# Step orders by pass, a second sum bank, and sums of squares given by ScalarE, in a graph network kernel

## The chip, the cores and the metric

The kernel runs on one core of one Trainium2 chip. The metric is the device time of one execution of the program in microseconds (us). In the text PE is TensorE, ACT is ScalarE, DVE is VectorE, POOL is GpSimd and SP is SyncE, which issues most of the transfers.

## What is computed

Four graph network blocks are applied to 50,000 nodes with 128 features each, and after each of them the block's output is added to its input and normalised over the features. 25,000 edges, sorted by target node, carry the messages. Cut to what matters:

```
x = layernorm(x + L0(x))     # attention over edges, 4 heads: softmax over a target's edges, gate, norm, leak
x = layernorm(x + L1(x))     # relu(W x[src] * weight), running max over a target's edges, relu(W [x, max])
x = layernorm(x + L2(x))     # messages added over a target's edges, then a GRU cell with tanh gates
x = layernorm(x + L3(x))     # two graph attention layers, each: softmax, weighted sum, y = x + sum,
                             # (y - mean) / sqrt(var + eps) * gamma + beta

def layernorm(x): m = mean(x); v = var(x); return (x - m) / sqrt(v + 1e-5)
```

A node without edges sees no message, so its block is a plain dense function of its own row. Centring is folded into the weights, so what is left of a layer norm is: the mean of the squares of a row, minus half a power of it, and a product.

## The kernel before

**Units.** All work goes by units of 512 rows, held as four tiles of 128 rows. There are 98 dense units for each of five dense layers (L0, L1, L2, L30 and L31, the last two for the two attention layers of block 3): each reads 512 nodes, applies the function of a node without edges, and stores them to the next layer's table. There are 49 edge units for each edge pass: `a0` and `b0` (block 0: logits, then messages), `e1`, `e2`, `a3.0`, `b3.0`, `a3.1` and `b3.1`. Between an a-pass and its b-pass a short softmax stage runs (`s0`, `s3.0`, `s3.1`). An edge pass's results go to rows of their own behind the nodes' rows, and the last pass scatters its rows into the output.

**Ticks.** `make_plan` lays all of it out on 657 ticks. An edge unit `u` of a pass has steps `k`, one tick after another; in a0, b0, e1 and e2 a new unit begins every second tick, in the other passes every tick. A dense unit begins in 75% to 100% of the ticks of an edge pass, depending on the pass. Dense unit `gd` that begins in tick t has its rows turned (transposed on PE, copied by ACT to `xT`) in t ("turn"), its first matmuls in t+1 ("first"), a second turn or a fold in t+2 ("turn_v", "fold"; in L2 "mix"), and in t+3 the last matmul into a bank of PSUM ("sum"), ACT's square of it into `xo`, DVE's sum of the squares along each row (`rowsum`, a TENSOR_REDUCE), the root, and DVE's product into `xo` (the "tail"), which SP stores. An edge unit ends in the same way, with `eo` (`kept` in b3.1) for `xo` and its own tail.

**What sets the order.** Each engine runs its own fixed list of instructions and waits on semaphores. The list of a tick is written out by hand, once for each engine and the same in all passes: on PE it is sum, edge steps 4 to 8, first, edge steps 2 and 3, turn_v, turn, edge steps 0 and 1:

```
for t in range(NT):
    if t - 3 in started:
        dense_sum(started[t - 3])
    edge_steps(t, (4, 5, 6, 7, 8))
    if t - 1 in started:
        dense_first(started[t - 1])
    edge_steps(t, (2, 3))
...
```

**The root** (Ln and Exp on ACT, `tails`) is given by POOL instead (`roots`, line 551 on) in ticks in which ACT holds the tanh table, which are those of e2 and of L2. POOL also issues the gathers of source rows into `kept`, four for each edge unit.

**Banks.** PSUM has eight banks, and `bank_for(b, freed_by)` makes PE wait until the bank's last reader is done. Every dense sum goes to bank 4, so the sum of unit gd waits for the tail of unit gd - 1. Bank 5 serves e2's first turn (`kept`), its gate z and step 3 in turn, bank 6 e2's second turn (`exd`), `hn` and the unit's sum.

**The steps that the prediction speaks of.** b3.0 on DVE: step 0 is L1733 and L1739 (the two products that make `ew`), step 1 the scan L1605; on PE, step 1 turns `ew`, and step 4 (L643 and L655, with `exd` and `agg`) makes the sum and waits for the scan. b3.1: on PE, step 4 (L643 and L655 with `x` and `epT`) and step 2 (with `exT` and `agg`); on ACT, L1313 squares step 4's sum, L1131 and L1137 give its root, L1304 squares step 2's, L1309 is step 3's copy, L1196 step 0's, L1103 and L1105 the other root. e2 on PE: step 2 begins with L868, the dense "first" of L2 with L710, the dense sum of L2 is L752. b0 on PE: step 5 is L643 (behind it L655 with `exT` and `epT`), step 2 begins with L648, and on DVE L1656 is step 3 and L1642 and L1649 are step 2.

Of the kernel before, what the change touches and what calls it, by code (L numbers as in the profile page):

```python
# [9 lines left out]
ALU = mybir.AluOpType  # L10
# [43 lines left out]
def make_plan(nd, ne):  # L54
# [55 lines left out]
    return ticks, started  # L110


def gnn_kernel(nc, x, src, dst, edge_type, edge_weight,
# [20 lines left out]
    with ctx:  # L134
# [113 lines left out]
        def kept_of(u):  # L248
# [50 lines left out]
                                "n diff leak e summed sq red ln rstd out", NE),  # L299
        }  # L300
        for l in range(2):
            s[f"a3.{l}"] = signals("edge", "turned_d copied_d dotp dot logits logged", NE)
            s[f"b3.{l}"] = signals("edge", "wa weighted turned_w scanned summed sq red ln rstd out", NE)
        s["b3.1"].update(signals("edge", "turned_d copied_d proj sq1 red1 ln1 rstd1 v turned_v act", NE))
# [25 lines left out]
        TAIL = {"b0": 5, "e1": 4, "e2": 5, "b3.0": 4, "b3.1": 4}  # L330

# [32 lines left out]
        def early_norms_at(t):  # L364
            return [(n, u) for n, u, k in plan[t]["edge"] if EARLY_NORM.get(n) == k]

# [259 lines left out]
        def _(pe):  # L626
# [102 lines left out]
            def dense_sum(gd):  # L729
# [14 lines left out]
                bank = bank_for(4, d["out"].at(gd))  # L744
# [280 lines left out]
            def edge_steps(t, ks):  # L1025
                for name, u, k in steps_at(t, ks):
                    if name == "a0":
                        edge_a0(u, k)
                    elif name == "b0":
                        edge_b0(u, k)  # L1030
                    elif name == "e1":
                        edge_e1(u, k)
                    elif name == "e2":
                        edge_e2(u, k)
                    elif name[:2] == "a3":
                        edge_a3(int(name[3]), u, k)
                    elif name[:2] == "b3":
                        edge_b3(int(name[3]), u, k)
                    elif name == "s0":
                        soft_0(k)  # L1040
                    else:
                        soft_3(int(name[3]), k)

            for t in range(NT):
                if t - 3 in started:
                    dense_sum(started[t - 3])
                edge_steps(t, (4, 5, 6, 7, 8))
                if t - 1 in started:
                    dense_first(started[t - 1])
                edge_steps(t, (2, 3))  # L1050
                if t - 2 in started:
                    dense_turn_v(started[t - 2])
                if t in started:
                    dense_turn(started[t])
                edge_steps(t, (0, 1))

        @block.scalar
        def _(act):
# [62 lines left out]
            def tails(t):  # L1121
# [4 lines left out]
                if tail is not None:  # L1126
                    act.wait_ge(*d["red"].at(tail))
                    sc.activation(dsm[tail % 4][:, 4, :], dsm[tail % 4][:, 3, :], ACT.Ln, bias=got(EPSC)).then_inc(d["ln"].sem, 1)
# [69 lines left out]
            def square_rows(name, u, bank):  # L1198
# [4 lines left out]
                sc.activation(flat(eo[u % 2]), banks[bank], ACT.Square, scale=INV_ROOT).then_inc(a["sq"].sem, 1)  # L1203
# [86 lines left out]
            def edge_b3(l, u, k):  # L1290
# [9 lines left out]
                elif k == 2:  # L1300
# [3 lines left out]
                    sc.activation(mid[u % 2], banks[6], ACT.Square, scale=INV_ROOT).then_inc(a["sq1"].sem, 1)  # L1304
# [5 lines left out]
                elif k == 4:  # L1310
                    act.wait_ge(*a["summed"].at(u))
                    act.wait_ge(*a["wa"].at(u))
                    sc.activation(flat(kept_of(u)), banks[4 + u % 2], ACT.Square, scale=INV_ROOT).then_inc(a["sq"].sem, 1)  # L1313
# [18 lines left out]
            def edge_steps(t, ks):  # L1332
                for name, u, k in steps_at(t, ks):
# [15 lines left out]
            for t in range(NT):  # L1349
                early_norms(t)  # L1350
                if t - 2 in started and started[t - 2] // ND == L2:
                    dense_turn_v(started[t - 2])
                if t - 3 in started:
                    dense_sum(started[t - 3])
                edge_steps(t, (4, 5, 6, 7, 8))
                if t - 1 in started:
                    dense_first(started[t - 1])
                if not tanh_at(t):
                    tails(t)
                edge_steps(t, (2, 3))  # L1360
                if t - 2 in started and started[t - 2] // ND != L2:
                    dense_turn_v(started[t - 2])
                if t - 1 in started:
                    dense_norm(started[t - 1])
                if t in started:
                    dense_turn(started[t])
                edge_steps(t, (0, 1))

        @block.vector
        def _(dve):  # L1370
# [156 lines left out]
            def tails(t):  # L1527
                tail = started.get(t - 3)
                if tail is not None:
                    dve.wait_ge(*d["rstd"].at(tail))  # L1530
                    ve.tensor_tensor(xo[tail % 3], rows4(banks[4]), along(dsm[tail % 4][:, 5, :]), ALU.mult  # L1531
                                     ).then_inc(d["out"].sem, 1)
                for name, u in tails_at(t):
# [60 lines left out]
            def dense_sum(gd):  # L1594
                dve.wait_ge(*d["sq"].at(gd))
# [79 lines left out]
            def edge_e2(u, k):  # L1675
# [48 lines left out]
            def edge_b3(l, u, k):  # L1724
# [20 lines left out]
                elif k == 4 and l == 0:  # L1745
                    dve.wait_ge(*a["sq"].at(u))
                    rowsum(m[:, 3, :], eo[u % 2], a["red"])
                elif k == 2 and l == 1:
                    dve.wait_ge(*a["sq1"].at(u))
                    rowsum(m[:, 0, :], rows4(mid[u % 2]), a["red1"])  # L1750
                elif k == 4 and l == 1:
                    dve.wait_ge(*a["sq"].at(u))
                    rowsum(m[:, 3, :], kept_of(u), a["red"])
# [138 lines left out]
            def edge_steps(t, ks):  # L1892
                for name, u, k in steps_at(t, ks):
# [17 lines left out]
            for t in range(NT):  # L1911
                early_norms(t)
                if t - 2 in started and started[t - 2] // ND == L2:
                    dense_turn_v(started[t - 2])
                if t - 3 in started:
                    dense_sum(started[t - 3])
                if t - 2 in started:
                    dense_fold(started[t - 2])
                edge_steps(t, (4, 5, 6, 7, 8))
                if t - 1 in started:  # L1920
                    dense_first(started[t - 1])
                tails(t)
                edge_steps(t, (2, 3))
                if t - 2 in started and started[t - 2] // ND != L2:
                    dense_turn_v(started[t - 2])
                if t - 1 in started:
                    dense_norm(started[t - 1])
                edge_fold(t)
                edge_steps(t, (0, 1))

# [26 lines left out]
```

## Time and profile before

| what | value |
|---|---|
| median of 3 runs | 4558.39 us (4557.0 to 4567.14) |
| the profiled execution, its own time | 4567.06 us |
| its span, from the first to the last instruction | 4565.3 us |
| mean granted clock of PE, share of full speed | 0.940 |
| busy: PE | 3582.6 us, 78% of the span |
| busy: DVE | 2898.1 us, 63% |
| busy: ACT | 2122.1 us, 46% |
| busy: POOL | 2103.2 us, 46% |

The shares are means over stages that have different limits, so they don't say which engine bounds a stage. By the times of the dense stores the passes lie in the span like this: a0 from 80 to 649 us, s0 to 740, b0 to 1532, e1 from 1547 to 2143, e2 from 2174 to 3028 (its first half with L2, from 2650 on with L30), a3.0 from 3042 to 3287, b3.0 from 3337 to 3847, a3.1 from 3865 to 4132, b3.1 from 4174 to the end.

### The profile page before, as it was taken

What the parts mean: (1) busy time and instruction counts of PE and PEld (TensorE: products, weight loads), DVE (VectorE), ACT (ScalarE), POOL (GpSimd) and SP (SyncE); (2) the same over time, 40 slices, a digit from 0 to 9 for tenths busy, and PEclk for the clock granted to TensorE, in tenths of its full rate; (3) what the DMA queues carried; (4) which work ended last, traced back from release to release, by engine and by line L of the source; (5) the groups of instructions that cost most, each with busy time, mean ns of one, the idle gap of its engine ahead of it and who ended that gap; (6) DMA issues with size and microseconds to landing.
All of it is one profiled execution on the core that took longest, in us unless ns stands there. A gap on an engine that the chain in (4) does not pass through costs nothing.

```text
span 4565.3 us, 65317 instructions
## 1 busy us (share of the span) xinstructions
PE 3582.6 (78%) x21452; PEld 2745.5 (60%) x21452; DVE 2898.1 (63%) x5211; ACT 2122.1 (46%) x4915; POOL 2103.2 (46%) x2218
## 2 busy tenths in 40 slices
PE   5999975777777798888888887777766667997776
PEld 4888875666666555554444444457645555885665
DVE  5556556566666677776566665555556665776776
ACT  2555544455555575555444433344333333663443
POOL 5666677775000436664444455447500002770555
PEclk9999998899999999999999999988778888998999
DMA  3444453233333454443333344446544444883332
GB/s 102 136 138 136 139 91 67 67 107 102 98 101 107 147 178 133 138 136 111 105 104 104 102 129 131 133 152 210 174 122 125 125 129 147 247 247 108 109 119 93
DMA packets 598038, 587.50 MB, mean 129 GB/s; under 512 B 70851, under 2 KB 431955, under 8 KB 597668
## 3 DMA queue, kind: packets, MB, share of 16 engines
q1 hardware_dynamic: 541260, 496.96, 36.3%
q0 software_dynamic: 56448, 86.36, 7.8%
q8 instruction: 180, 2.95, 0.3%
q14 instruction: 150, 1.23, 0.1%
HBM read 381.07 MB, written 206.27 MB: 129 GB/s over the span
## 4 chain that ended last, share of the span: by engine, by line
PE 49%; DVE 21%; issue 10%; ACT 10%; POOL 8%; SPq 1%; DMA 1%; DVEq 0%; another core or an unknown queue 0%; ACTq 0%; POOLq 0%
PE psum L655 27%; POOL kept L542 4%; PE psum L639 4%; PE psum L643 4%; DVE agg L1605 3%; DVE xo L1531 3%; DVE dsm L1511 2%; PE psum L710 2%; POOL dsm L559 1%; DVE esm L1511 1%; POOL esm L565 1%; PE psum L711 1%; PE psum L752 1%; PE psum L708 1%; DVE mid L1649 1%
## 5 line engine op out<-in xcount | busy, mean ns | idle before, releaser
L542 POOL DMA_INDIRECT kept<-table,row_at x784 | 807.7, 1030 | 1214.1 <-DMA table<-eo 992.4
L643 PE MATMUL psum<-split,ones_bf 128*128 128x512 bf16 x637 | 257.2, 404 | 504.8 <-issue 136.0
L1511 DVE TENSOR_REDUCE dsm<-xo 128x4 f32<-128x512 f32 x490 | 333.2, 680 | 390.6 <-ACT xo L1189 390.4
L1189 ACT ACTIVATE xo<-psum 128x512 f32<-128x512 f32 x490 | 292.0, 596 | 595.9 <-PE psum L655 495.0
L1531 DVE TENSOR_TENSOR xo<-psum,dsm 128x512 f32<-128x512 f32 x490 | 337.0, 688 | 168.4 <-ACT dsm L1134 94.8
L643 PEld LDWEIGHTS psum<-split,ones_bf 128*128 128x128 bf16 x637 | 63.3, 99 | 580.9 <-issue 413.5
L655 PE MATMUL psum<-wt,xT 128*128 128x128 f32 x2352 | 397.4, 297 | 0.0
L655 PEld LDWEIGHTS psum<-wt,xT 128*128 128x128 f32 x2352 | 371.8, 212 | 17.4 <-issue 3.6
L639 PE MATMUL psum<-ident,xr 128*128 128x128 f32 x1960 | 311.3, 284 | 26.1 <-DVE embed_s L1507 13.5
L639 PEld LDWEIGHTS psum<-ident,xr 128*128 128x128 f32 x1960 | 247.7, 147 | 113.8 <-issue 83.5
L619 POOL DMA_INDIRECT out_x<-kept,end_at x196 | 199.6, 1018 | 247.4 <-DVE kept L1536 199.3
L752 PE MATMUL psum<-wt,pT 128*128 128x128 f32 x1568 | 218.0, 283 | 118.0 <-DVE xo L1531 117.7
L1511 DVE TENSOR_REDUCE esm<-eo 128x4 f32<-128x512 f32 x196 | 134.0, 684 | 265.8 <-ACT eo L1203 265.8
L1203 ACT ACTIVATE eo<-psum 128x512 f32<-128x512 f32 x196 | 117.0, 597 | 373.9 <-PE psum L655 319.8
L1142 ACT COPY xT<-psum 128x512 f32<-128x512 f32 x490 | 279.6, 571 | 17.6 <-PE psum L639 17.4
L752 PEld LDWEIGHTS psum<-wt,pT 128*128 128x128 f32 x1568 | 194.6, 194 | 152.9 <-issue 151.0
L557 POOL TENSOR_SCALAR dsm<-dsm 128x4 f32<-128x4 f32 x135 | 69.4, 514 | 423.2 <-DVE dsm L1511 423.2
L655 PE MATMUL psum<-wt,pT 128*128 128x128 f32 x1568 | 264.3, 282 | 0.0
L655 PEld LDWEIGHTS psum<-wt,pT 128*128 128x128 f32 x1568 | 231.4, 199 | 47.7 <-issue 47.7
L577 POOL DMA_INDIRECT exd<-in_x,dst_at x196 | 185.1, 945 | 150.5 <-DMA xd<-exd 93.8
L1605 DVE TENSOR_TENSOR_SCAN agg<-mask,agg,psum 128x512 f32<-128x512 bf16 x192 | 244.5, 1274 | 3.4 <-PE psum L655 3.4
L639 PE MATMUL psum<-ident,exd 128*128 128x128 f32 x1372 | 216.0, 282 | 19.9 <-ACT mid L1233 19.1
(334 smaller groups left out, 9363.4 us busy)
## 6 DMA issues: line engine op xcount, KB each, us to landing
table<-xo SPq DMA_DIRECT2D x392, 256.0 KB
xr<-table SPq DMA_DIRECT2D x392, 256.0 KB
exd<-table SPq DMA_DIRECT2D x294, 256.0 KB, 4.3
table<-eo SPq DMA_DIRECT2D x196, 256.0 KB
x<-table SPq DMA_DIRECT2D x147, 256.0 KB, 2.9
mask<-same_row SPq DMA_DIRECT2D x245, 128.0 KB, 4.5
xr<-in_x SPq DMA_DIRECT2D x98, 256.0 KB
out_x<-xo SPq DMA_DIRECT2D x98, 256.0 KB
```

Of the source, the lines that this page charges most:

```text
L542: gp.indirect_dma_start(out=kept[:, G * u + j, :], out_offset=None, in_=table, in_offset=bass.IndirectOffsetOnAxis(ap=rows_at[:, G * u + j ...
L577: gp.indirect_dma_start(out=exd[u % 4][:, j, :], out_offset=None, in_=x, in_offset=bass.IndirectOffsetOnAxis(ap=dst_at[:, G * u + j:G * u ...
L619: gp.indirect_dma_start(out=out, out_offset=bass.IndirectOffsetOnAxis(ap=end_at[:, G * u + j:G * u + j + 1], axis=0), in_=kept[:, G * u + ...
L639: last = te.transpose(bank[:, j * P:(j + 1) * P], rows_in[:, j, :], ident[:, :])
L643: te.matmul(rows4(bank), ones_bf[:, 0:P], split[:, i, 0:P].unsqueeze(1).broadcast_to([P, G, P]), start=True, stop=True)
L655: return te.matmul(to, lhsT, rhs, start=False, stop=True, skip_group_check=True)
L752: last = te.matmul(tile(bank, j), tile(pt, j), wt[:, CEN if layer == L1 else HALFC, :], start=True, stop=True)
L1142: sc.copy(xT[gd % 3], banks[0]).then_inc(d["copied"].sem, 1)
L1189: sc.activation(flat(xo[gd % 3]), banks[4], ACT.Square, scale=INV_ROOT).then_inc(d["sq"].sem, 1)
L1511: ve.tensor_reduce(to, squares, AX, ALU.add).then_inc(signal.sem, 1)
L1531: ve.tensor_tensor(xo[tail % 3], rows4(banks[4]), along(dsm[tail % 4][:, 5, :]), ALU.mult).then_inc(d["out"].sem, 1)
L1605: ve.tensor_tensor_scan(agg[u % 2], mask[u % 3], values, agg[(u - 1) % 2][:, EB - 1:EB] if u else 0.0, ALU.mult, op1).then_inc(a["scanned" ...
```

## The change

1. The list of a tick becomes a table, `ORDER`, by engine and by the pass whose edge steps the tick holds. Two or so lines of it:

```diff
+ORDER = {
+    "PE": {
...
+        "e2": "turn sum 3 5 1 4 2 first turn_v 0".split(),
...
+    "DVE": {
...
+        "b3.0": "early mix turn_v sum 0 fold 4 first tail edge_tail norm edge_fold 1".split(),
```

Orders differ from before in a0, b0, e2, a3.0, b3.0 and b3.1. In e1, in the softmax stages, in a3.1 and in the ticks between passes they are those of before. DVE's tail of dense units and that of edge units are now two entries (`dense_tail`, `edge_tails`).

2. Dense sums of odd units go to a second bank in three layers:

```diff
+        def sum_bank(gd):
+
+            layer, i = divmod(gd, ND)
+            if layer == L1 and i >= ND - 3:
+                return 4
+            return {L1: 3, L30: 2, L31: 2}.get(layer, 4) if gd % 2 else 4
...
-                bank = bank_for(4, d["out"].at(gd))
+                bank = bank_for(sum_bank(gd), d["out"].at(gd))
```

3. In e2, b3.0 and b3.1 (both of its norms) and in the dense layer L30, ACT squares tile by tile, with its accumulator written out, and DVE's row sum goes:

```diff
+            def square_sums(to, sums, rows, signal):
+
+                for j in range(G):
+                    last = sc.activation(to[:, j, :], rows[:, j, :], ACT.Square, scale=INV_ROOT, accum_out=sums[:, j:j + 1])
+                last.then_inc(signal.sem, 1)
...
-                sc.activation(flat(xo[gd % 3]), banks[4], ACT.Square, scale=INV_ROOT).then_inc(d["sq"].sem, 1)
+                if gd // ND == L30:
+                    square_sums(xo[gd % 3], dsm[gd % 4][:, 3, :], rows4(banks[sum_bank(gd)]), d["red"])
+                    return
+                sc.activation(flat(xo[gd % 3]), banks[sum_bank(gd)], ACT.Square, scale=INV_ROOT).then_inc(d["sq"].sem, 1)
...
-                    sc.activation(mid[u % 2], banks[6], ACT.Square, scale=INV_ROOT).then_inc(a["sq1"].sem, 1)
+                    square_sums(rows4(mid[u % 2]), esm[u % 4][:, 0, :], rows4(banks[6]), a["red1"])
...
-                elif k == 5:
-                    dve.wait_ge(*a["sq"].at(u))
-                    rowsum(esm[u % 4][:, 3, :], eo[u % 2], a["red"])
```

That is 98 + 49 + 49 + 2 * 49 = 294 squares in four instructions each, and 294 row sums fewer. ACT's root of a dense tail also waits for the root of the unit before.

DVE in one tick of b3.0 before (dense unit in sum, first and norm; `dsm<-xo`, `esm<-eo` and `dsm<-vr` are row sums, the last row is the scan):

```order
L1511 TENSOR_REDUCE dsm<-xo 128x4
L1511 TENSOR_REDUCE esm<-eo 128x4
L1511 TENSOR_REDUCE dsm<-vr 128x4
L1531 TENSOR_TENSOR xo<-psum,dsm 128x512
L1536 TENSOR_TENSOR eo<-psum,esm 128x512
L1524 TENSOR_TENSOR vr<-psum,dsm 128x512
L1733 TENSOR_TENSOR ew<-kept,logit 128x512
L1739 SCALAR_TENSOR_TENSOR ew<-exd,logit,ew 128x128 x4
L1605 SCALAR_TENSOR_TENSOR agg<-mask,agg,psum 128x512
```

The same engine and place now:

```order
L1599 TENSOR_REDUCE dsm<-xo 128x4
L1822 TENSOR_TENSOR ew<-kept,logit 128x512
L1828 SCALAR_TENSOR_TENSOR ew<-exd,logit,ew 128x128 x4
L1599 TENSOR_REDUCE dsm<-vr 128x4
L1619 TENSOR_TENSOR xo<-psum,dsm 128x512
L1626 TENSOR_TENSOR eo<-psum,esm 128x512
L1612 TENSOR_TENSOR vr<-psum,dsm 128x512
L1697 SCALAR_TENSOR_TENSOR agg<-mask,agg,psum 128x512
```

Step 0 (`ew`, two rows) moved from behind the three products to ahead of the row sum of "first", and the edge unit's row sum is gone; the scan is still last.

PE from e2's step 0 on before, in ticks of which the first holds no dense "first" (`xr` is the dense turn, `wt,pT` the dense sum, `wt,epT` step 5, `agg,wt` alone step 3, `onehot` and `ew,wt` step 1, `xT,wt` the dense "first"):

```order
L639 MATMUL psum<-ident,kept 128x128 x4
L639 MATMUL psum<-ident,exd 128x128 x4
L752 MATMUL psum<-wt,pT 128x128 x4
L882 MATMUL psum<-wt,epT 128x128 x4
L877 MATMUL psum<-agg,wt 128x512
L639 MATMUL psum<-ident,xr 128x128 x4
L862 MATMUL psum<-onehot,embed_s 128x512
L655 MATMUL psum<-ew,wt 128x512
L752 MATMUL psum<-wt,pT 128x128 x4
L710 MATMUL psum<-xT,wt 128x512
L711 MATMUL psum<-xT,wt 128x512
L713 MATMUL psum<-ones_bf,split 128x512
```

And now (`exT,wt` and `agg,wt` begin step 2):

```order
L701 MATMUL psum<-ident,kept 128x128 x4
L701 MATMUL psum<-ident,exd 128x128 x4
L701 MATMUL psum<-ident,xr 128x128 x4
L814 MATMUL psum<-wt,pT 128x128 x4
L939 MATMUL psum<-agg,wt 128x512
L944 MATMUL psum<-wt,epT 128x128 x4
L924 MATMUL psum<-onehot,embed_s 128x512
L717 MATMUL psum<-ew,wt 128x512
L701 MATMUL psum<-ident,xr 128x128 x4
L814 MATMUL psum<-wt,pT 128x128 x4
L930 MATMUL psum<-exT,wt 128x512
```

The dense turn leads the tick, steps 3, 5 and 1 follow the sum, and step 2 comes ahead of the dense "first", which is last but for step 0.

ACT in one tick of b3.1 before (`kept` and `mid` are the two squares, `esm` the roots, `epT` and `exT` the copies):

```order
L1313 ACTIVATE kept<-psum 128x512
L1131 ACTIVATE esm<-esm,derived 128x4
L1137 ACTIVATE esm<-esm 128x4
L1304 ACTIVATE mid<-psum 128x512
L1309 COPY epT<-psum 128x512
L1196 COPY exT<-psum 128x512
L1103 ACTIVATE esm<-esm,derived 128x4
L1105 ACTIVATE esm<-esm 128x4
```

And now:

```order
L1256 ACTIVATE kept,esm<-psum 128x128 x4
L1199 ACTIVATE esm<-esm,derived 128x4
L1205 ACTIVATE esm<-esm 128x4
L1256 ACTIVATE mid,esm<-psum 128x128 x4
L1389 COPY epT<-psum 128x512
L1273 COPY exT<-psum 128x512
L1169 ACTIVATE esm<-esm,derived 128x4
L1171 ACTIVATE esm<-esm 128x4
```

The order stays; each of the two squares is four instructions with two outputs.

## Rows read from the trace of the kernel before

**Rows 1.** Stretches: length; busy PE, PEld, DVE, ACT, POOL; clock, DMA share, GB/s

```profile
100.00:640.00 540.00, 496.54 (x3803) 435.29 (x3802) 322.01 (x715) 311.82 (x789) 348.66 (x369) 1.00 0.48 134
...
880.00:1520.00 640.00, 484.18 (x3385) 407.19 (x3383) 406.82 (x725) 335.30 (x864) 176.71 (x182) 0.96 0.33 99
...
1700.00:2140.00 440.00, 387.53 (x1774) 238.49 (x1773) 336.32 (x496) 262.13 (x442) 253.88 (x289) 1.00 0.45 131
...
2190.00:2640.00 450.00, 381.56 (x1433) 208.93 (x1431) 287.90 (x446) 193.64 (x319) 190.44 (x209) 0.95 0.37 103
...
2660.00:3020.00 360.00, 280.55 (x1241) 167.56 (x1239) 210.44 (x319) 127.79 (x218) 181.07 (x201) 0.96 0.45 126
...
3350.00:3840.00 490.00, 330.77 (x1793) 253.12 (x1793) 296.94 (x534) 156.15 (x452) 0.00 (x0) 0.87 0.43 124
...
4190.00:4540.00 350.00, 262.67 (x1908) 225.16 (x1907) 259.60 (x473) 145.12 (x379) 187.79 (x184) 0.99 0.37 111
```

**Rows 2.** VectorE's scans: ns min/median/max, first to last start; e2 twice, b3.0, b3.1

```profile
L1605 DVE TENSOR_TENSOR_SCAN agg<-mask,agg,psum x23: 1273/1279/1281, 2203.3 to 2624.3; 128x512 f32<-128x512 bf16 x23
...
L1605 DVE TENSOR_TENSOR_SCAN agg<-mask,agg,psum x24: 1273/1274/1280, 2662.3 to 3003.9; 128x512 f32<-128x512 bf16 x24
...
L1605 DVE TENSOR_TENSOR_SCAN agg<-mask,agg,psum x48: 1272/1273/1276, 3359.4 to 3839.9; 128x512 f32<-128x512 bf16 x48
...
L1605 DVE TENSOR_TENSOR_SCAN agg<-mask,agg,psum x48: 1271/1273/1277, 4194.0 to 4535.9; 128x512 f32<-128x512 bf16 x48
```

**Rows 3.** GpSimd by line in a3.0

```profile
L542 POOL DMA_INDIRECT kept<-table,row_at x182 | 176.2, 968 | 55.5 <-issue 55.5
```

**Rows 4.** Timeline of one tick of b3.0: start, length in us

```profile
3504.15 0.38 PE L643 MATMUL psum<-split,ones_bf 128*128 128x512 bf16 x1 [1.46 <-issue]
...
3506.32 0.60 ACT L1203 ACTIVATE eo<-psum 128x512 f32<-128x512 f32 x1 [2.99 <-PE psum L655]
...
3508.05 0.69 DVE L1511 TENSOR_REDUCE dsm<-vr 128x4 f32<-128x512 f32 x1 [0.42 <-ACT vr L1167]
...
3508.66 0.68 DVE L1531 TENSOR_TENSOR xo<-psum,dsm 128x512 f32<-128x512 f32 x1
...
3510.45 0.68 DVE L1733 TENSOR_TENSOR ew<-kept,logit 128x512 f32<-128x512 f32 x1
...
3513.66 0.59 PE L643 MATMUL psum<-split,ones_bf 128*128 128x512 bf16 x1 [5.40 <-issue]
```

**Rows 5.** ScalarE by line and form in b3.1

```profile
L1137 ACT ACTIVATE esm<-esm 128x4 f32<-128x4 f32 x47 | 9.6, 205 | 1.5
```

**Rows 6.** Timeline of one tick of b3.1

```profile
4353.30 0.58 ACT L1309 COPY epT<-psum 128x512 f32<-128x512 f32 x1
...
4353.94 0.39 PE L643 MATMUL psum<-split,ones_bf 128*128 128x512 bf16 x1
...
4356.11 0.60 ACT L1313 ACTIVATE kept<-psum 128x512 f32<-128x512 f32 x1 [1.31 <-PE psum L655]
...
4358.37 0.30 ACT L1131 ACTIVATE esm<-esm,derived 128x4 f32<-128x4 f32 x1 [1.66 <-DVE esm L1511]
```

**Rows 7.** Waits of TensorE in the first stretch of e2

```profile
PE psum L710 <- ACT xT L1142: 23.3, 22, 1.9
```

**Rows 8.** Waits of TensorE in the second stretch of e2

```profile
PE psum L868 <- DVE agg L1605: 44.6, 24, 2.0
```

**Rows 9.** Waits of TensorE in b0

```profile
PE psum L643 <- ACT exT L1196: 59.0, 41, 2.3
PE psum L648 <- DVE agg L1605: 33.6, 41, 1.4
```

**Rows 10.** SyncE's queue in the second stretch of e2, start and length in us

```profile
2808.37 0.37 SPq L498 DMA_DIRECT2D table<-eo  x1
...
2810.37 0.45 SPq L433 DMA_DIRECT2D xr<-table  x1
```

**Rows 11.** Transfers by the page: count, KB each, median us to landing

```profile
exd<-table SPq DMA_DIRECT2D x294, 256.0 KB, 4.3
```

More of the change, by code:

```diff
@@ L1044, in _ @@
             for t in range(NT):
[L1045 to L1055, printed above, removed]
+                for stage in order_of(t, "PE"):
+                    if stage == "sum":
+                        if t - 3 in started:
+                            dense_sum(started[t - 3])
+                    elif stage == "first":
+                        if t - 1 in started:
+                            dense_first(started[t - 1])
+                    elif stage == "turn_v":
+                        if t - 2 in started:
+                            dense_turn_v(started[t - 2])
+                    elif stage == "turn":
+                        if t in started:
+                            dense_turn(started[t])
+                    else:
+                        edge_steps(t, stage)
         @block.scalar
@@ L1202, in square_rows @@
                     act.wait_ge(*e_stored.at(u - 2, STORES.index(name)))
-                sc.activation(flat(eo[u % 2]), banks[bank], ACT.Square, scale=INV_ROOT).then_inc(a["sq"].sem, 1)
+                if name in ADDED:
+                    square_sums(eo[u % 2], esm[u % 4][:, 3, :], rows4(banks[bank]), a["red"])
+                else:
+                    sc.activation(flat(eo[u % 2]), banks[bank], ACT.Square, scale=INV_ROOT).then_inc(a["sq"].sem, 1)
             def edge_a0(u, k):
@@ L1349, in _ @@
             for t in range(NT):
[L1350 to L1367, printed above, removed]
+                for stage in order_of(t, "ACT"):
+                    if stage == "early":
+                        early_norms(t)
+                    elif stage == "mix":
+                        if t - 2 in started and started[t - 2] // ND == L2:
+                            dense_turn_v(started[t - 2])
+                    elif stage == "sum":
+                        if t - 3 in started:
+                            dense_sum(started[t - 3])
+                    elif stage == "first":
+                        if t - 1 in started:
+                            dense_first(started[t - 1])
+                    elif stage == "tails":
+                        if not tanh_at(t):
+                            tails(t)
+                    elif stage == "turn_v":
+                        if t - 2 in started and started[t - 2] // ND != L2:
+                            dense_turn_v(started[t - 2])
+                    elif stage == "norm":
+                        if t - 1 in started:
+                            dense_norm(started[t - 1])
+                    elif stage == "turn":
+                        if t in started:
+                            dense_turn(started[t])
+                    else:
+                        edge_steps(t, stage)
         @block.vector
@@ L1911, in _ @@
             for t in range(NT):
[L1912 to L1929, printed above, removed]
+                for stage in order_of(t, "DVE"):
+                    if stage == "early":
+                        early_norms(t)
+                    elif stage == "mix":
+                        if t - 2 in started and started[t - 2] // ND == L2:
+                            dense_turn_v(started[t - 2])
+                    elif stage == "sum":
+                        if t - 3 in started:
+                            dense_sum(started[t - 3])
+                    elif stage == "fold":
+                        if t - 2 in started:
+                            dense_fold(started[t - 2])
+                    elif stage == "first":
+                        if t - 1 in started:
+                            dense_first(started[t - 1])
+                    elif stage == "tail":
+                        dense_tail(t)
+                    elif stage == "edge_tail":
+                        edge_tails(t)
+                    elif stage == "turn_v":
+                        if t - 2 in started and started[t - 2] // ND != L2:
+                            dense_turn_v(started[t - 2])
+                    elif stage == "norm":
+                        if t - 1 in started:
+                            dense_norm(started[t - 1])
+                    elif stage == "edge_fold":
+                        edge_fold(t)
+                    else:
+                        edge_steps(t, stage)
 _INS = ['x', 'src', 'dst', 'edge_type_9', 'edge_weight',
```

83 lines of the change are left out of this document (61 added, 22 removed).

## The prediction

> **What bounds the kernel now.** I read the busy time by stretch first, one stretch for each kind of pass [rows 1]. The passes follow one another, each waiting for the stores of the one before, so each can be read by itself. The reader is to see two kinds. In a0 and in e1 (rows from 100 and from 1700) PE is busy 92% and 88% at a granted clock of 1.00: these are PE's own. In b0 it is 76%, in e2 85% and 78%, in b3.0 68% at a clock of 0.87, in b3.1 75%, while DVE, ACT and POOL aren't full either: there an order or a latency is the limit, and this is what the change touches. For the length of a tick I took the scans, one for each edge unit [rows 2]: 48 scans of b3.0 lie between 3359.4 and 3839.9, so 10.2 us to a tick; b3.1 takes 341.9/47 = 7.27; e2, in which a unit begins every second tick, takes 421.0/22 = 19.1 for a pair of ticks with L2 and 341.6/23 = 14.9 with L30. Last come the waits and the timeline of one tick in each of these. One kind of pass can't gain from any order: in a3.0 POOL issues a gather every (176.2 + 55.5)/182 = 1.27 us without ever waiting for anything but issue [rows 3], and 196 of them are 249 us, which is the pass. a3.1 has as many gathers. I put both at no change.
>
> **The price that no row shows: a tile's square with its accumulator written out.** The square that goes is 0.60 us for 512 columns [rows 4], and the row sum that goes is 0.69 [rows 4]. The smallest instruction of ACT, 128x4, takes 0.205 [rows 5]. On a line through the two, 128 columns take 0.30. Four of them, each starting some 0.07 before the one ahead has ended, take 0.9 us if the sum costs nothing more: the lower bound. If each tile's accumulator also costs a whole instruction of the smallest size, it is 4 x 0.5 = 2.0: the upper bound. I take 1.45, in the middle, since writing out four numbers is nearest to the smallest instruction, but would overlap. So ACT pays 0.85 more for each group, DVE pays 0.69 less, and the path from the bank to the sum of squares is about as long as before (1.45 against 0.60 + 0.69 and a handover). There are 294 such groups.
>
> The Trainium skill (ScalarE: Activation LUTs, What ACT_TABLE_LOAD costs) has an ACTIVATE with immediate scale and bias at 186 ns + 0.833 ns a column, back-to-back ones overlapping by about 93 ns. For 512 columns that is 613 ns, and the trace's 0.60 agrees. By it, four tiles would be some 0.9 us, my lower bound, before what the accumulator costs; the whole sum would then end near 4196 instead of 4290 (below, the case with cheap squares).
>
> **b3.0: 85 us.** In one tick with a dense unit [rows 4] the loop is closed by the scan: PE's step 4 starts at 3504.15, ACT squares its sum from 3506.32, DVE gives row sums (the last, of "first", from 3508.05), three products 0.60 apart (3508.66 to 3510.45), step 0 from 3510.45, the scan of 1.27, and step 4 starts again at 3513.66: 9.5 us. In the new order step 0 comes ahead of "first" and of the tails, when DVE waits for PE and ACT anyway: its 1.84 (from 3510.45 to the scan, 3513.66 - 0.10 - 1.27) leaves the loop. But on ACT, four tile squares, the copy of turn_v (0.58, as the copy in [rows 6]) and then the square of "first" (0.60) now come before DVE's row sum. New loop: 2.17 (PE to ACT) + 1.45 + 0.58 + 0.60 + 0.69 + 3 x 0.60 + 1.27 + handovers 0.2 = 8.75. Ticks lack one or another of these pieces since dense units begin in 80% of them: I take 0.5 off on average, 8.25, and add 0.2 for what is left of the halved clock. PE's own work, 330.8/490 x 10.2 = 6.9 us a tick at that clock, fits in, and with the dense sum and turns ahead of step 4 it has work while the scan runs. 10.2 - 8.45 = 1.75, in some 50 ticks 87; I take 85. Bounds by the square: 60 to 110.
>
> **b3.1: 37 us.** Before, the loop runs through both row sums, step 0 and the scan on DVE. Now DVE has two products (0.68 each), step 0 (1.84) and the scan (1.27), 4.5 us, and the loop goes through ACT [rows 6]: from the start of step 3's copy to PE's step 4 0.64 (4353.30 to 4353.94), to ACT's square 2.17 (to 4356.11), square 1.45, handover 0.1, Ln 0.30 and Exp 0.205 [rows 5, 6], square 1.45, and the copy again: 6.3, with gaps 6.5 against 7.27. That is 0.77 x 48 = 37. Here the price counts twice a tick: at 0.9 us a tick is 5.4 (gain 90), at 2.0 it is 7.6 (a loss of 16). PE needs 262.7/350 x 7.27 = 5.5 and POOL's scatter 4 x 1.27 = 5.1.
>
> **e2 with L2: 68 us.** PE waits for xT, 23.3 us in 22 pairs [rows 7], since ACT's copy of the dense turn stands behind the tanh of step 3, and that behind DVE's step 3, which came after both tails. Now the turn leads the tick on PE and comes early on ACT, and on DVE step 3 and the scan pass ahead of the edge tail. The dense "first" of L2, four matmuls of 512 columns, is PE's last long piece of a tick, so that it covers the scan, the roots on POOL and the tail that the next sum's bank waits for. Followed through for a pair of ticks I find nothing that PE then has to wait for. PE's own work is 381.6/450 x 19.1 = 16.2 a pair, part of it at half clock. At 97% busy, and with 0.3 back from the clock, that is 16.4: 2.7 less, in 25 pairs 68. Lower bound 30 (xT's wait alone, 1.06 a pair), upper 90 (all of PE's idle time, 68.4/450 of the pass, and half the lost clock).
>
> **e2 with L30: 25 us.** Step 2 waits 44.6/24 = 1.86 a pair for the scan [rows 8]. In the new order the scan goes ahead of the edge tail and of step 3, 1.3 us earlier, and turn and sum still lie between step 1 and step 2 on PE; but DVE's dense tail, behind a square of 1.45 and POOL's root, is ahead of the scan. I expect 0.9 of the wait to stay, so 1.0 x 25. Bounds 0 and 50.
>
> **b0: 45 us.** PE's step 5 waits 59.0/41 = 1.44 a pair for the copy to exT, and step 2 waits 0.82 for the scan [rows 9]. exT's copy moves ahead of the dense copy to xT: some 0.6 sooner. The scan moves ahead of the edge tail and of step 3 (two instructions of DVE): the 0.82 can go. But those two, and a row sum, a fold and the dense tail, are now between the scan and DVE's small step L1642, which ACT's gate waits for, and that gives part back. Of 1.4 I keep 1.0, in some 45 pairs. The dense sum's second bank in L1 is inside this. Bounds 0 and 95 (both waits whole, 2.26 in 42 pairs).
>
> **a0: 10 us.** PE idles 43.5 of 540 [rows 1]; DVE's leak goes ahead of a small copy of logits, and PE's second turn ahead of step 2. A quarter of it; bounds 0 and 30. e1, the softmax stages, a3.1 and the gaps keep their order, and I count nothing.
>
> **Sum.** 85 + 37 + 68 + 25 + 45 + 10 = 270. The profiled execution took 4567.1, so its like would take 4297. The median of the runs before is 8.7 below the profiled one (4558.4), which gives 4288: I say 4290. A difference under 0.2% (9 us) I take for no change.
>
> **Rivals.**
> Dear squares: a group costs 2.0. A price 1 us higher costs 2 x 48 us in b3.1, 50 in b3.0 and 25 in e2's pairs with L30, 171 in all: 0.55 x 171 = 94, so 4385. For it: nothing here shows an accumulator being written out. b3.1's tick would then be longer than before. Chance 0.17.
> Late loads in e2: SP issues in order. There the edge store leaves at 2808.37 and the load of the next xr 2.0 us behind it [rows 10]. DVE's edge tail is now last in its tick, while PE's turn, which waits for that xr two ticks on, is first. With L30 a pair is some 13.8 us; the tail ends about 8 us into it, the load is issued at 10, and a load of that size lands 4.3 us later [rows 11]: at 14.3, half a microsecond late. That alone is 13 us in 25 pairs; but a late turn also delays the tail and the store that the next load stands behind, and if this loop sets the pace in both halves, e2 gives back its 93 us: 4380. Chance 0.13.
> Cheap squares: 0.9 a group, 94 less: 4196. Or e2 and b0 reach their upper bounds, about the same. Chance 0.2.
> Slower: ACT becomes the bound through the squares. The 270 us are eaten up when a group costs 270/171 = 1.6 more than 1.45, that is 3.0 us or 0.76 a tile; at 3.5 it would be 4640. A tile would have to cost more than a square of 512 columns (0.60); so 0.04.
> The change does nothing: the waits only change their names, since loops through several engines bind rather than PE's order. b3.0's loop speaks against it, as step 0 is in it and needs nothing from it. 4558, chance 0.02.
> The forecast itself, 4240 to 4340: 0.42; the 0.02 left over lies anywhere.
>
> Range 4180 to 4420, which holds the forecast, the dear squares, the late loads and most of the cheap case. Faster 0.94, same 0.02, slower 0.04.
>
> **What the profile would show.** The scans of b3.0 about 8.5 us apart and of b3.1 6.5; a pair of e2's ticks at 16.4 and 13.9; b0's pairs 1 us shorter; a3.0 and a3.1 as long as before. Between the first and the last tile of a group some 1.1 us of start time. DVE's row sums down by 294 x 0.69 = 203 us, ACT's busy time up by 294 x 0.85 = 250. PE's granted clock in b3.0 above 0.87. I am wrong if ACT has no idle time left in b3.1, if PE waits for xr in e2, or if b3.0's loop still runs through step 0.

## The result, and the profile after

| kernel | median | runs | ratio to before, 95% interval |
|---|---|---|---|
| before | 4557.7 us | 4 | |
| changed | 4233.2 us (4227.3 to 4239.5) | 4 | 0.9284 [0.9263, 0.9305] |

7.2% faster. The forecast was 4290 with a range of 4180 to 4420, so the time is 57 us under the point. What the page says of the whole, in two lines (busy time and share by engine, then the costliest wait that is new):

```profile
PE 3513.3 (83%) x21452; PEld 2702.2 (64%) x21452; DVE 2704.4 (64%) x4917; ACT 2284.0 (54%) x6973; POOL 2079.4 (49%) x2218
...
L701 PE MATMUL psum<-ident,xr 128*128 128x128 f32 x1960 | 319.1, 288 | 154.5 <-DMA xr<-table 136.1
```

PE does the same 21,452 matmuls in a shorter span. DVE has 194 us less of work (2898.1 before; the forecast was 203 less), ACT 162 more (2122.1 before; the forecast was 250 more). And PE now stands idle 136.1 us before the dense turn, waiting for the rows `xr` to land; that wait was not among the large ones before.

Stretches of the same kinds as in [rows 1], in the same columns (length; busy time of PE, PEld, DVE, ACT, POOL; clock, DMA share, GB/s), of the changed kernel: b0, e2 with L2, e2 with L30, b3.0, b3.1.

```profile
860.00:1440.00 580.00, 473.97 (x3390) 395.38 (x3390) 405.04 (x727) 335.43 (x864) 187.60 (x190) 0.99 0.38 111
...
2095.00:2475.00 380.00, 353.69 (x1439) 204.15 (x1440) 273.44 (x426) 208.21 (x478) 193.00 (x212) 1.00 0.44 124
2495.00:2885.00 390.00, 302.81 (x1223) 188.87 (x1221) 163.91 (x253) 155.11 (x620) 162.40 (x195) 0.89 0.40 115
...
3200.00:3580.00 380.00, 300.49 (x1804) 225.01 (x1805) 264.39 (x486) 180.51 (x789) 0.00 (x0) 0.97 0.56 163
...
3920.00:4200.00 280.00, 258.89 (x1890) 221.81 (x1889) 205.07 (x372) 195.29 (x1040) 179.93 (x183) 0.99 0.47 136
```

PE's share rose from 76% to 82% in b0, from 85% to 93% in e2 with L2, from 68% to 79% in b3.0 and from 75% to 92% in b3.1. Only in e2 with L30 it did not rise (78% both), and there the granted clock fell from 0.96 to 0.89. The scans, one for each edge unit, give the length of a tick as in [rows 2] (two stretches of e2, b3.0, b3.1):

```profile
L1697 DVE TENSOR_TENSOR_SCAN agg<-mask,agg,psum x23: 1270/1273/1281, 2111.2 to 2459.6; 128x512 f32<-128x512 bf16 x23
...
L1697 DVE TENSOR_TENSOR_SCAN agg<-mask,agg,psum x23: 1270/1280/1281, 2507.1 to 2874.8; 128x512 f32<-128x512 bf16 x23
...
L1697 DVE TENSOR_TENSOR_SCAN agg<-mask,agg,psum x48: 1270/1272/1274, 3210.1 to 3577.7; 128x512 f32<-128x512 bf16 x48
...
L1697 DVE TENSOR_TENSOR_SCAN agg<-mask,agg,psum x47: 1279/1280/1280, 3927.8 to 4196.3; 128x512 f32<-128x512 bf16 x47
```

For the passes themselves I take the time between the last dense tail of one and the last of the next, in the two profiled executions:

| part | ticks | before | changed | difference | forecast |
|---|---|---|---|---|---|
| a0 | 99 | 649.4 | 641.4 | -8 | -10 |
| s0 | 7 | 90.4 | 86.8 | -4 | 0 |
| b0 | 102 | 792.1 | 716.3 | -76 | -45 |
| e1 | 101 | 595.5 | 596.2 | +1 | 0 |
| e2 with L2 | 51 | 476.5 | 402.2 | -74 | -68 |
| e2 with L30 | 51 | 377.4 | 412.6 | +35 | -25 |
| a3.0 | 50 | 245.2 | 244.3 | -1 | 0 |
| s3.0 | 9 | 49.5 | 34.9 | -15 | 0 |
| b3.0 | 51 | 509.7 | 395.8 | -114 | -85 |
| a3.1 | 50 | 266.7 | 258.9 | -8 | 0 |
| b3.1 and the end | | 391.6 | 324.5 | -67 | -37 |
| the span | | 4565.3 | 4226.8 | -338 | -270 |

The stage s3.1 and the gaps, which aren't listed, make up the rest. One part has the wrong sign. Where a pass is the same in two kernels, its time differs from one profiled execution to another by some us: b0's part with L1, for example, took 599.2 to 605.8 us in the eight kernels (the changed one and seven below) that share its orders and banks. A difference of that size in one row says little.

**The square by tiles.** ACT in b3.1, start and length of each instruction:

```profile
4000.44 0.28 ACT L1256 ACTIVATE kept<-psum 128x128 f32<-128x128 f32 x1 [1.31 <-PE psum L717]
4000.61 0.19 ACT L1256 ACTIVATION_READ_ACCUMULATOR kept<-psum 128x1 f32 x1
4000.70 0.27 ACT L1256 ACTIVATE kept<-psum 128x128 f32<-128x128 f32 x1
4000.86 0.20 ACT L1256 ACTIVATION_READ_ACCUMULATOR kept<-psum 128x1 f32 x1
...
4001.20 0.28 ACT L1256 ACTIVATE kept<-psum 128x128 f32<-128x128 f32 x1
4001.36 0.22 ACT L1256 ACTIVATION_READ_ACCUMULATOR kept<-psum 128x1 f32 x1
4001.61 0.30 ACT L1199 ACTIVATE esm<-esm,derived 128x4 f32<-128x4 f32 x1
```

Each tile is two instructions, but they overlap (the third tile is left out above): a tile begins 0.25 us after the one ahead, and a group takes 1.14 us from 4000.44 to the end of the last read. I had 1.45.

**e2 with L30.** What PE waits for there (us in total, times, longest), and the load in question in the timeline (start, length, the idle time before it):

```profile
PE psum L701 <- DMA xr<-table: 61.2, 23, 4.4
PE psum L701 <- ACT mid L1358: 20.0, 23, 0.9
PE psum L930 <- DVE agg L1697: 5.4, 16, 0.4
```

```profile
2636.64 1.12 PE L701 MATMUL psum<-ident,xr 128*128 128x128 f32 x4 [1.89 <-DMA xr<-table]
...
2644.85 0.69 DVE L1626 TENSOR_TENSOR eo<-psum,esm 128x512 f32<-128x512 f32 x1
...
2645.56 0.37 SPq L560 DMA_DIRECT2D table<-eo  x1
...
2647.58 0.45 SPq L495 DMA_DIRECT2D xr<-table  x1
...
2653.50 1.12 PE L701 MATMUL psum<-ident,xr 128*128 128x128 f32 x4 [2.32 <-DMA xr<-table]
```

The edge tail, last in DVE's tick, ends at 2645.54. SP stores it, issues three other loads and then xr's at 2647.58. PE had been ready for the turn at 2651.2 and gets it at 2653.5. From the late turn before, at 2636.64, this is a closed loop: 8.9 us to the end of the edge tail, 2.0 to the issue, 5.9 to the next late turn, 16.9 in all, against the 367.7/22 = 16.7 of a pair by the scans. The wait for the scan, 44.6 us in [rows 8], is down to 5.4: the order did what it was for there, and a new wait of 61.2 took its place.

### The profile page after: what moved, and what is told of

The parts are those of the page before. It is cut to its first block, busy times and chain, and to the rows that moved or that the text cites. A ratio compares the mean times of both kernels' runs of the same rounds, so it can differ in the third digit from the quotient of the medians.

```text
span 4226.8 us, 67435 instructions
## 1 busy us (share of the span) xinstructions
PE 3513.3 (83%) x21452; PEld 2702.2 (64%) x21452; DVE 2704.4 (64%) x4917; ACT 2284.0 (54%) x6973; POOL 2079.4 (49%) x2218
## 4 chain that ended last, share of the span: by engine, by line
PE 51%; DVE 16%; ACT 9%; issue 9%; POOL 7%; DMA 6%; SPq 2%; DVEq 0%; ACTq 0%; POOLq 0%
PE psum L717 26%; PE psum L701 6%; DMA xr<-table 5%; POOL kept L604 5%; PE psum L705 3%; DVE xo L1619 2%; DVE agg L1697 2%; DVE dsm L1599 2%; PE psum L770 2%; PE psum L814 2%; POOL dsm L621 1%; PE psum L772 1%; DVE mid L1741 1%; PE psum L773 1%; ACT eo L1256 1%
## 5 line engine op out<-in xcount | busy, mean ns | idle before, releaser
L604 POOL DMA_INDIRECT kept<-table,row_at x784 | 798.6, 1019 | 1003.5 <-DMA table<-eo 781.8
L1599 DVE TENSOR_REDUCE dsm<-xo 128x4 f32<-128x512 f32 x392 | 266.9, 681 | 293.9 <-ACT xo L1266 292.2
L701 PE MATMUL psum<-ident,xr 128*128 128x128 f32 x1960 | 319.1, 288 | 154.5 <-DMA xr<-table 136.1
L1266 ACT ACTIVATE xo<-psum 128x512 f32<-128x512 f32 x392 | 233.3, 595 | 377.2 <-PE psum L717 299.2
L1256 ACT ACTIVATE eo<-psum 128x128 f32<-128x128 f32 x392 | 102.9, 277 | 233.0 <-PE psum L717 177.0
L645 POOL DMA_INDIRECT row_of<-own_row,end_at x196 | 195.0, 995 | 65.0 <-issue 65.0
```

Source lines behind the costliest of these rows:

```text
L604: gp.indirect_dma_start(out=kept[:, G * u + j, :], out_offset=None, in_=table, in_offset=bass.IndirectOffsetOnAxis(ap=rows_at[:, G * u + j ...
L645: gp.indirect_dma_start(out=row_of, out_offset=bass.IndirectOffsetOnAxis(ap=end_at[:, t:t + 1], axis=0), in_=own_row[:, t:t + 1], in_offse ...
L701: last = te.transpose(bank[:, j * P:(j + 1) * P], rows_in[:, j, :], ident[:, :])
L1266: sc.activation(flat(xo[gd % 3]), banks[sum_bank(gd)], ACT.Square, scale=INV_ROOT).then_inc(d["sq"].sem, 1)
L1599: ve.tensor_reduce(to, squares, AX, ALU.add).then_inc(signal.sem, 1)
```

## The experiments

The first four ask where the loss in e2 comes from, and which part of the change carries the gain.

**Loads a tick earlier.**

```diff
-                if t + 2 in started:
-                    dense_load(started[t + 2])
+                if t + 3 in started:
+                    dense_load(started[t + 3])
```

> The changed kernel with one number changed: SyncE issues the load of a dense unit three ticks ahead of its turn instead of two. Orders, banks and squares are untouched. Late loads (my theory of e2's second half, in which the changed kernel takes 413 us against 377 before and TensorE waits 61.2 us of 390 for xr): the wait goes, a pair of ticks falls from 16.8 to about 14, e2 with L30 to some 345 us, the whole to about 4165. Rival, the longer squares on ScalarE and the root behind them hold the loop through the scan and the tail: the wait for xr only turns into a wait for the scan or the tail, and the time stays within 15 us of 4233.

Measured: 4104.2 us, ratio 0.9001 [0.8986, 0.9016]. e2 with L30 takes 305.1 us, 107 less than in the changed kernel and 72 less than before the change. The other passes lie within 10 us of the changed kernel; e2 with L2 is 392.9 us, 9 less, so the loads were a little late there too. In the second half of e2 (waits, then a stretch in the columns of [rows 1], then the scans):

```profile
PE psum L701 <- ACT mid L1358: 19.1, 22, 0.9
PE psum L930 <- DVE agg L1697: 7.4, 22, 0.4
```

```profile
2490.00:2770.00 280.00, 248.84 (x1175) 157.53 (x1190) 154.10 (x238) 150.61 (x624) 155.72 (x190) 1.00 0.53 156
```

```profile
L1697 DVE TENSOR_TENSOR_SCAN agg<-mask,agg,psum x22: 1270/1276/1280, 2495.5 to 2752.2; 128x512 f32<-128x512 bf16 x22
```

No wait for xr is among the rows, PE is busy 89%, the clock is 1.00 again, and a pair of ticks takes 256.7/21 = 12.2 us against 16.7. The cause is shown, and it cost more than the wait of 61.2/23 = 2.7 a pair: PE's own busy time was 302.8/390 x 16.7 = 13.0 a pair with the waits, at a clock of 0.89, and is 248.8/280 x 12.2 = 10.9 without them.

**The turn late instead.** In ticks of e2 with a dense unit of L30:

```diff
+            if first == "e2" and t - 1 in started and started[t - 1] // ND == L30:
+                first = "e2.30"
...
+        "e2.30": "sum 3 5 1 4 2 first turn_v turn 0".split(),
...
+        "e2.30": "early mix sum 4 5 2 first tails turn_v norm turn 0 1 3".split(),
```

> The changed kernel, but in those ticks of e2 whose dense unit belongs to L30 the dense turn goes back to near the end of the tick, on TensorE and on ScalarE, loads still two ticks ahead. Late loads: the turn needs its rows one long tick later, so the wait for xr goes here too, and e2's second half comes to 345 to 365 us, the whole to 4165 to 4190. Rival (the squares hold the loop): no change beyond 15 us.

Measured: 4184.8 us, ratio 0.9169 [0.9153, 0.9186], e2 with L30 363.6 us. Same cause, other cure, and a weaker one: 49 us instead of 107.

**Squares alone.** The changed kernel with the table's default row in every tick and `sum_bank` always 4.

> The changed kernel with the old order in every tick and bank 4 for every dense sum, so that only the squares with accumulators are left of the change. A group of four measures 1.14 us from start to end, 0.14 less than the square and row sum before (0.60 + 0.69). If the orders carry most of the gain, this is some 40 to 60 us under the kernel before (4500 to 4520), nearly all of it in b3.1, whose tick would go from 7.27 to about 6.4 as DVE's two row sums leave its loop (1.37 less, 0.54 more on ScalarE). If the squares carry it: under 4450, with b3.0 below 9 us a tick.

Measured: 4474.4 us, ratio 0.9815 [0.9799, 0.9832]: 85 us less than the 4559.7 of the kernel before in the same set of runs, more than I expected. Of that 53 are in b3.1 (338.3 us), 14 in e2 with L30, 7 in b3.0; a0 makes 9 of it, though no square there changed, so a0 differs by that much from one execution to the next. A tick of b3.1 is (4437.4 - 4148.1)/47 = 6.16 us, nearer than the 6.4 expected:

```profile
L1696 DVE TENSOR_TENSOR_SCAN agg<-mask,agg,psum x48: 1266/1268/1281, 4148.1 to 4437.4; 128x512 f32<-128x512 bf16 x48
```

**Orders and banks without squares.** Squares of 512 columns and DVE's row sums at the steps' places in the new order.

> The changed kernel with its orders and banks, but the squares as before: one instruction of 512 columns and a row sum on DVE at the place that the table's steps give it. If the orders carry most: 4270 to 4320, b3.0 at some 8 us a tick, b3.1 at 6.7 to 7.2. If the two parts need each other (orders that only pay with the row sums gone): above 4350.

Measured: 4220.3 us, ratio 0.9259 [0.9242, 0.9276]. That is not slower than the whole change; the intervals overlap. b3.1 takes 326.0 us with row sums and 324.5 with tile squares, b3.0 383.8 against 395.8. So the tile squares are worth 53 us in b3.1 under the old order and nothing clear of the noise under the new one, and in b3.0 they cost 12. In b3.1 the two parts of the change remove the same wait. Before, TensorE waited 87.0 us there for DVE's product into `mid`; with the orders alone it waits 20.2 and is busy 258.43 of 280:

```profile
PE psum L643 <- DVE mid L1516: 87.0, 47, 4.2
```

```profile
PE psum L705 <- DVE mid L1601: 20.2, 24, 2.2
```

```profile
3905.00:4185.00 280.00, 258.43 (x1878) 221.84 (x1878) 250.73 (x463) 145.24 (x373) 181.19 (x180) 0.99 0.48 137
```

The changed kernel has PE as busy in b3.1 (258.89 of 280), so little is left there for the squares to give. No dense unit runs in b3.1, and the new rows of the table for PE and ACT name its edge steps in the old sequence: it is DVE's order that does this (step 0 ahead of the edge tail, step 2's row sum behind it). e2 with L2 takes 399.4 us without tile squares and 402.2 with them, and its dense sums stay in bank 4, so its 74 us come from the orders.

The next four take single pieces out of the changed kernel or add the two findings.

**Earlier loads, no squares.** The kernel of the last experiment with the loads of the first.

> Orders and banks of the changed kernel, loads of dense units three ticks ahead, squares as before the change (512 columns and a row sum on DVE). If what the squares cost in b3.0 (384 us without them against 396 with them) is all they cost, this is some 10 to 20 us faster than the kernel with earlier loads and squares, 4085 to 4095. If they help e2 once the loads are in time (its second half 305 us with them), this is slower there by more than 12 us, and the two come out even or this one slower, 4105 to 4130.

Measured: 4106.1 us, ratio 0.9015 [0.8999, 0.9030]: even with the kernel that has the tile squares. In the profiles they trade: b3.0 383.2 us against 393.6, e2 with L30 315.9 against 305.1.

**One bank.** `sum_bank` always returns 4, all else as changed.

> The changed kernel with every dense sum in bank 4. Before the change TensorE waited 28.2 us of 640 in b0 for the tail of the unit before (L1's sum). If the bank is worth its wait: b0's part with L1 25 to 30 us longer, e1's with L1 5 longer, b3.0 up to 30 longer since its tail comes late in DVE's order, in all 4270 to 4300. If other waits hid behind it: under 4245.

Measured: 4308.8 us, ratio 0.9450 [0.9434, 0.9466]: the bank is worth 76 us, a little over the expectation, but elsewhere than I thought. b0 with L1 is 607.2 us, 8 longer, not 25 to 30, and hardly outside the 599.2 to 605.8 of the kernels with two banks; b3.0 is 45 longer, s3.0 10 and a3.1 8. Its wait is back in b3.0 (waits of TensorE):

```profile
PE psum L705 <- DVE xo L1619: 60.3, 27, 2.6
PE psum L701 <- DVE vr L1612: 31.3, 20, 2.8
```

**b3.0's step 0 late.**

```diff
-        "b3.0": "early mix turn_v sum 0 fold 4 first tail edge_tail norm edge_fold 1".split(),
+        "b3.0": "early mix turn_v sum fold 4 first tail edge_tail norm edge_fold 0 1".split(),
```

> The changed kernel with one name moved in one row of the table: DVE's step 0 of b3.0 back behind the products, ahead of the scan. If step 0's 1.84 us had been in the loop that closes through the scan: b3.0's tick goes from 7.8 to some 9.4, the pass 75 to 90 us longer, the whole 4305 to 4325. Rival (the loop goes through TensorE's earlier sum and turns): less than 30 us.

Measured: 4381.6 us, ratio 0.9608 [0.9591, 0.9626]. b3.0 takes 536.4 us, 141 more than in the changed kernel and 27 more than before the change. One name in one row of the table holds more than the pass gained.

```profile
L1697 DVE TENSOR_TENSOR_SCAN agg<-mask,agg,psum x47: 1271/1275/1276, 3219.3 to 3719.6; 128x512 f32<-128x512 bf16 x47
```

```profile
3200.00:3720.00 520.00, 357.87 (x1810) 266.41 (x1809) 266.18 (x494) 183.01 (x796) 0.00 (x0) 0.85 0.42 121
```

A tick is 500.3/46 = 10.9 us instead of 7.8. Of the 3.1, step 0 itself is 1.84. The clock is down to 0.85 from 0.97, with PE busy 69%: PE's own work grew from 300.5/380 x 7.8 = 6.2 us a tick to 357.9/520 x 10.9 = 7.5. That growth is another 1.3. It lies on the loop, as the time from PE's step 4 to ACT's square shows. Here it is 3.28 us (3.76 in the next tick):

```profile
3503.89 0.38 PE L705 MATMUL psum<-split,ones_bf 128*128 128x512 bf16 x1 [1.98 <-issue]
...
3505.22 1.91 PE L717 MATMUL psum<-wt,agg 128*128 128x128 f32 x8
...
3507.17 0.28 ACT L1256 ACTIVATE eo<-psum 128x128 f32<-128x128 f32 x1 [6.02 <-PE psum L717]
```

In the changed kernel it is 2.16:

```profile
3298.21 0.38 PE L705 MATMUL psum<-split,ones_bf 128*128 128x512 bf16 x1
...
3299.28 1.05 PE L717 MATMUL psum<-wt,agg 128*128 128x128 f32 x8
...
3300.37 0.28 ACT L1256 ACTIVATE eo<-psum 128x128 f32<-128x128 f32 x1 [3.13 <-PE psum L717]
```

**b0 with DVE's old order.**

```diff
-        "b0": "mix sum early 5 first fold tail 2 turn_v norm edge_fold 0 1 3 edge_tail".split(),
+        "b0": "early mix sum fold 5 first tail edge_tail 2 3 turn_v norm edge_fold 0 1".split(),
```

> The changed kernel with DVE's old order in b0, TensorE's and ScalarE's new. If the scan's place ahead of the edge tail and the leak is what shortened b0: its part with L1 goes from 599 to 640 us or more. If ScalarE's copy to exT ahead of the copy to xT and the second bank did it: it stays under 620.

Measured: 4275.2 us, ratio 0.9377 [0.9361, 0.9392]. b0 with L1 takes 634.2 us, between the two bounds: of the 70.6 that it gained, DVE's order carries 35, and the second bank at most 8; the rest is left for the orders of PE and ACT, which no run takes apart. The scan is what PE waits for again (this kernel, then the changed one):

```profile
PE psum L710 <- DVE agg L1697: 51.0, 41, 2.8
PE psum L705 <- ACT exT L1273: 43.0, 41, 1.8
```

```profile
PE psum L705 <- ACT exT L1273: 42.9, 41, 1.8
PE psum L710 <- DVE exT L1748: 18.8, 32, 1.6
```

**A version that beats both.** Earlier loads, tile squares everywhere but in b3.0, where the square is one instruction again with DVE's row sum at step 4. Beside it, on the same chip, the kernel with earlier loads and all squares, and the kernel before with earlier loads.

```diff
-        ADDED = ("e2", "b3.0", "b3.1")
+        ADDED = ("e2", "b3.1")
...
+                elif k == 4 and l == 0:
+                    dve.wait_ge(*a["sq"].at(u))
+                    rowsum(m[:, 3, :], eo[u % 2], a["red"])
```

> The changed kernel with dense loads three ticks ahead, and in b3.0 alone the edge unit's square as one instruction of 512 columns with DVE's row sum. The runs so far have b3.0 some 10 us shorter without the tile squares, and e2 with L30 11 us shorter with them. If the two add up: 4090 to 4097, against 4104 for the kernel with earlier loads and all tile squares. If the end of b3.0 only moves where the next pass waits: the same as that one.

Measured: 4089.8 us, ratio 0.8975 [0.8963, 0.8988].

> The kernel with dense loads three ticks ahead and all tile squares once more, beside the one with b3.0's square whole: 4100 to 4109, as measured before.

Measured: 4110.1 us, ratio 0.9016 [0.9004, 0.9029]. The intervals don't touch, so the whole square in b3.0 is worth some 0.4%. Of the 20 us between the medians the profiles show 10 in b3.0, which takes 380.4 us with it and 390.4 without.

> The kernel before the change with one number changed: dense loads three ticks ahead. In its trace TensorE hardly waits for xr, so if the late loads of the changed kernel are made by its order (the turn first, the edge tail last), this gives nothing: within 10 us of 4558. If they were late all along and hidden behind other waits, e2's second half gets shorter by over 20 us.

Measured: 4553.8 us, ratio 0.9990 [0.9980, 0.9999], no more than the 0.2% that I take for no change, and e2's second half has not moved (377.4 both). The late loads are the new order's own.

## Why the prediction came out as it did

The forecast's direction held, and most of its gains came where it put them. That the sum came within 57 us is in part luck: the gains in b0, b3.0 and b3.1 were some 90 us larger than I said, and e2 with L30 was 60 us worse, with the wrong sign.

- **e2 with L30, forecast -25, measured +35: the step that failed.** The prediction names "PE waits for xr in e2" as a sign of being wrong, and it does. I kept the lateness of xr as a rival with 0.13 and set its cost in the sum to nothing. In the rival I had the parts nearly right: edge tail about 8 us into the pair, issue at 10, 4.3 us to land, half a microsecond late. I had also seen that a late turn delays the tail and store that the next load stands behind. What I did not do was to follow this loop to its own period. It closes at 16.9 us, as the timeline above shows, with 5.9 us from the issue to the turn and not 4.3 (why a load takes longer there stays open), and the wait was 61.2/23 = 2.7 a pair. The two runs that give the load more time, by different means, return 107 and 49 us. With L2 in e2 the same order waits 8.6 us in 380, since the dense "first" makes the tick long enough; that half I had followed through, and there the forecast of 16.4 us a pair met 348.4/22 = 15.8.
- **The price of a square group, 1.45, is 1.14**, with 0.76 us from the first tile's start to the last's where I expected 1.1. By my factor of 171 this is 53 us over all, nearly the whole miss of the point. But the factor was wrong too: it took each group to be on the critical path under the new order. With row sums instead, the same orders give the same time within the intervals. Of my two bounds for the price the lower was the nearer; worked as I gave it, 4 x 0.30 less three overlaps of 0.07, it is 0.99 and not 0.9.
- **b3.0, -85, measured -114.** The loop through step 0 was the right one, and the run with step 0 put back shows it at 141 us. I computed 8.45 a tick and got 367.6/47 = 7.8. The cheaper square gives 0.3 of the 0.65. The second bank, which I gave nothing here, is worth 45 us by its own run; with the square that is more than the 29 that were missing, so either the two overlap or some other piece of my sum was too small, and no run says which. The square by tiles delays the square of "first" behind it, as I wrote, and costs 12 us.
- **b3.1, -37, measured -67.** Tick 268.5/46 = 5.84 against 6.5 expected; two squares at 1.14 take 0.62 off my loop and make it 5.9, and PE does wait at its end for the copy epT, 19.0 us in 47 ticks. But that agreement is not proof of the loop: PE's own work is 258.9/280 x 5.84 = 5.4 of the tick, and with row sums, so with another loop, the tick is 272.5/46 = 5.92 (scans from 3908.1 to 4180.6). That the row sums had to leave DVE for this gain is what the prediction had wrong: moved in DVE's list they cost nothing.
- **b0, -45, measured -76.** I kept 1.0 of a pair, and 14.9 - 13.4 = 1.5 went. The scan's wait is gone, as said; the wait for exT went from 1.44 to 42.9/41 = 1.05 a pair, less than the 0.6 I had counted. The clock, 0.96 before and 0.99 now, gave back some of what I had taken off for L1642; I hadn't counted it here. The dense sum's wait for the tail of the unit before, 28.2 us in 640, is gone too; with one bank it is back at 28.3 us, and the pass is only 8 us longer.
- **What I held for unchanged.** a3.0 stayed, since POOL sets it [rows 3]. a3.1 lost 8 us though it has as many gathers: with one bank it takes 266.7 us, with two 258.9, so POOL alone was not its limit. PE is busy 249.97 of 250 us there before and 235.00 of 235 now; by what the bank shortens it these rows don't show. s3.0 lost 15, 10 of them by the bank. a0, forecast -10, came out at -8, but it took 640.2 to 649.4 us in three profiles with the old order and 635.5 to 642.5 in ten with the new one, so a part of the 8 is noise.
- The Trainium skill (ScalarE: Activation LUTs, What ACT_TABLE_LOAD costs) gives 186 + 0.833 x 128 = 293 ns for a tile; the trace has 0.28, so it agrees. An overlap of about the 93 ns that it gives for back-to-back ones is there too: the read starts 0.11 before its square ends, and the next tile 0.10 before the read ends. My estimate by it for four tiles, 0.9, had no term for the reads; the measured 1.14 is 0.25 more.

The rival on the other side needed 3.0 us a group and was never near. That the change does nothing is refuted by the time, and its reason by b3.0, where one name in DVE's list is worth 141 us.

## What to carry to other kernels

When an engine's queue is put in a new order, follow each load that the queue waits for back through the issuing queue as well, to the store that stands ahead of it: a load distance of two ticks that had been enough (one more gives the old order at most 0.2%) became the new bound, and one more tick of distance was worth 129 us here, 3% of the kernel. Look for the work in a loop that doesn't need the loop, and move it to where its engine waits anyway: one name in one row was 141 us. And when two edits both relieve the same engine, test each alone and both together: the squares were worth 85 us by themselves and nothing clear of the noise on top of the orders.

## What the runs showed of the hardware

- A square with its accumulator written out is two rows on ACT, ACTIVATE 0.28 and ACTIVATION_READ_ACCUMULATOR 0.2 us for a 128x128 tile, 0.25 apart from tile to tile; the changed kernel's trace has 1176 of each. The list of instructions of the program has only the first of them.
- A stretch that waits more also computes slower: b3.0's matmul work for the same instructions took 6.2 us a tick at a granted clock of 0.97 and 7.5 at 0.85, with part of it at 1.2 GHz, the lower level, instead of 2.4. The eight matmuls of step 4 took 1.91 us instead of 1.05 right after PE had been idle 1.98 us; by the tick, PE's idle time was 10.9 - 7.5 = 3.4 us instead of 7.8 - 6.2 = 1.6.
